# A four-layer decoder on one core: the first experts' down product transposed over 512 tokens, and norms begun inside the other experts stages

### What does this kernel compute?

```python
def body(out, inputs):              # layer 0, 8 experts, hidden 512
    e, gw, uw, dw = inputs
    ...
    h = jax.nn.silu(xf @ gw.T) * (xf @ uw.T)
    eo = h @ dw.T
    out = out + mask[:, None].astype(xf.dtype) * eo * mean_w
    return (out, None)
```

### Which lines change?

In the first experts stage the down weights and h are split into a high and a low fp32r part, the weights on GpSimd, h on ScalarE (high) and GpSimd (low). The down product becomes three fp32r products over 512 tokens with the weights stationary, so that its output is transposed. It runs three items behind the hidden products. ScalarE copies each finished bank to SBUF, TensorE turns it back into the same bank in four 128 x 128 transposes, and VectorE adds it to x two batches later. Buffers of this stage lie over those of the norm.

In the experts stages of layers 1 and 2 the norms of batches 0 and 1 for the stage behind are cut into pieces and issued between the items; in layer 2 the last two experts are taken batch by batch. Pieces that find no item left are issued after the last item. The stage behind then norms batches 2 and 3 only, one batch at a time. Layer 3's gamma and beta move from VectorE to ScalarE's copy of the turned tiles. In the masked cross attention the mask rows are stored through ScalarE's queue, and the third set of stacked operands is loaded earlier.

```diff
...
+DOUBLE_PIECES = 9
+def vector_double_piece(dve, ch, net, lo, hi, i):
...
-                lo, hi = (0,) + normed[0:2], normed
+            def norm(b):
+                lo, hi = b * QT, (b + 1) * QT
                 if page:
-                    vector_layernorm_of(dve, ch, net.x, n, lo[i], hi[i]).then_inc(sem("xn_ready"), 1)
-                    return
-                vector_double_norm(dve, ch, net, first, lo[i], hi[i])
-                tiles = n.xn[:, lo[i]:hi[i], :]
-                ch.link(dve.tensor_tensor(tiles, tiles, over(w("a3_g"), 1, hi[i] - lo[i]), ALU.mult))
-                dve.tensor_tensor(tiles, tiles, over(w("a3_b"), 1, hi[i] - lo[i]), ALU.add).then_inc(sem("xn_ready"), 1)
+                    ch.link(vector_layernorm_of(dve, ch, net.x, n, lo, hi))
+                else:
+                    for i in range(DOUBLE_PIECES):
+                        vector_double_piece(dve, ch, net, lo, hi, i)
+                dve.sem_inc(sem("xn_ready"), 1)
             def rotate(b):
                 for i, (name, hi, lo) in enumerate(sides):
@@ -765,15 +781,15 @@
                     dve.tensor_tensor(full[:, b % 2, i], turned[:, 0, :], turned[:, 1, :], ALU.add).then_inc(sem(f"{name}_full"), 1)
                     dve.wait_ge(sem(f"{name}_full"), b + 1)
-            norm(0)
-            norm(1)
-            if page:
-                rotate(0)
-            norm(2)
-            if page:
-                for b in range(1, B):
+            lead = early + 1 if early else 2
+            for b in range(early, lead):
+                norm(b)
+            for b in range(B):
+                if page:
                     rotate(b)
-            dve.wait_ge(sem("xn_ready"), 3)
+                if lead + b < B:
+                    norm(lead + b)
...
-                nc.scalar.copy(xnT[:, b * S:(b + 1) * S], ps[6 + b % 2][:]).then_inc(sem("xnT_ready"), 1)
+                at, bank = xnT[:, b * S:(b + 1) * S], ps[6 + b % 2][:]
+                if page:
+                    taken = nc.scalar.copy(at, bank)
+                else:
+                    taken = nc.scalar.activation(at, bank, ACT.Identity, scale=w("a3_g"), bias=w("a3_b"))
+                taken.then_inc(sem("xnT_ready"), 1)
...
+            low_queries(1)
+            load_stacks(2)
+            for b in range(2, B):
                 low_queries(b)
             for n in range(LAST):
                 values(n)
-                if n + 2 < LAST:
...
-            if k.masked:
-                sp.wait_ge(sem("mask_rows"), 1)
-                for i in range(mask_rows):
-                    part = k.mrows[0:HEADS, i]
-                    sp.dma_start(keys[:, :, MASKROW + i, :].rearrange("b h c -> h b c"), part).then_inc(net.stacked_sem[0], 16)
-                    sp.dma_start(net.rest_mask(MASKROW + i), part[:, :, KMAIN:KPAD]).then_inc(net.stacked_sem[0], 16)
...
+            def store_mask_rows():
+                for b in range(B):
+                    act.wait_ge(net.stacked_sem[b], net.stacked[b])
+                act.wait_ge(sem("mask_ready"), 1)
+                for i in range(mask_rows):
+                    part = k.mrows[0:HEADS, i]
+                    act.dma_start(keys[:, :, MASKROW + i, :].rearrange("b h c -> h b c"), part).then_inc(net.stacked_sem[0], 16)
+                    act.dma_start(net.rest_mask(MASKROW + i), part[:, :, KMAIN:KPAD]).then_inc(net.stacked_sem[0], 16)
...
+            if k.masked:
+                store_mask_rows()
...
-    pairs = [(e, b) for e in range(experts) for b in range(B)]
+    apart = experts - min(experts, 2) if ahead else experts
+    pairs = [(e, b) for e in range(apart) for b in range(B)]
+    pairs += [(e, b) for b in range(B) for e in range(apart, experts)]
     work = [(m, i) for m in range(len(pairs)) for i in range(tiles)]
+    pieces = DOUBLE_PIECES if norm_kind == "double" else PIECES
+    stretch = (experts - apart) * tiles
+    begin = apart * B * tiles + stretch + 2
     with nc.Block() as block:
...
+                b, piece = divmod(n - begin, max(stretch, pieces))
+                if 0 <= b < ahead and piece < pieces:
+                    norm_piece(b, piece)
+            done = max(0, len(work) - begin)
+            for b in range(ahead):
+                for piece in range(pieces):
+                    if b * max(stretch, pieces) + piece >= done:
+                        norm_piece(b, piece)
...
+class Turned:
+    def __init__(self, net, sb, tiles):
+        self.kinds, self.tiles = 2, tiles
+        self.wring = 2 * tiles
+        self.x_hi, self.x_lo = sb("x_hi", [P, B * S], F32R), sb("x_lo", [P, B * S], F32R)
+        self.w_hi, self.w_lo = sb("w_hi", [P, self.wring, 2 * P], F32R), sb("w_lo", [P, self.wring, 2 * P], F32R)
+        self.d_hi, self.d_lo = sb("d_hi", [P, self.wring, P], F32R), sb("d_lo", [P, self.wring, P], F32R)
+        self.h_hi, self.h_lo = sb("h_hi", [P, HRING, S], F32R), sb("h_lo", [P, HRING, S], F32R)
+        turned = net.xnT_all[:].rearrange("p (i q) -> p i q", q=S)
+        normed = net.n.xn[:].rearrange("p (i t) d -> p i (t d)", t=QT)
+        self.t, self.a = turned[:, 0:2], turned[:, 2:4]
+        self.h, self.y = normed[:, 0:RING], normed[:, RING]
+def cut_down(net, pool, k, name, i, e, before):
+    n, done = (e * k.tiles + i) % k.wring, before + i + 1
+    src = net.w(name.format(e))[:, i * P:(i + 1) * P]
+    if e >= 2:
+        pool.wait_ge(net.sem("h_used"), ((e - 1) * B - 1) * k.tiles + i + 1)
+    pool.tensor_copy(k.d_hi[:, n], src).then_inc(net.sem("d_hi_ready"), 1)
+    pool.wait_ge(net.sem("d_hi_ready"), done)
+    pool.tensor_tensor(k.d_lo[:, n], src, k.d_hi[:, n].bitcast(F32), ALU.subtract).then_inc(net.sem("d_ready"), 1)
+    pool.wait_ge(net.sem("d_ready"), done)
+def turned_block(net, k, names, experts):
+    nc, sem, ps, w = net.nc, net.sem, net.ps, net.w
+    first, down = names
+    tiles = k.tiles
+    pairs = [(e, b) for e in range(experts) for b in range(B)]
+    work = [(m, i) for m in range(len(pairs)) for i in range(tiles)]
+    with nc.Block() as block:
+        @block.gpsimd
+        def _(pool):
+            for i in range(tiles):
+                cut_down(net, pool, k, down, i, 0, 0)
+            for n, (m, i) in enumerate(work):
+                e, b = pairs[m]
+                pool.wait_ge(sem("h_high"), n + 1)
+                nc.gpsimd.tensor_tensor(k.h_lo[:, n % HRING], k.h[:, n % RING], k.h_hi[:, n % HRING].bitcast(F32), ALU.subtract).then_inc(sem("h_parts"), 1)
+                at = b * tiles + i - 3
+                if e + 1 < experts and at % 3 == 0 and 0 <= at // 3 < tiles:
+                    cut_weight(net, pool, k, first, tiles, e + 1, at // 3, e * tiles)
+                    cut_down(net, pool, k, down, at // 3, e + 1, (e + 1) * tiles)
+            pool.wait_ge(sem("h_parts"), len(work))
+        @block.vector
+        def _(dve):
+            ch = Chain(dve, sem("dve_chain"))
+            def add_expert(m):
+                e, b = pairs[m]
+                x = x_of(net, b)
+                dve.wait_ge(sem("turned"), m + 1)
+                if m >= B:
+                    dve.wait_ge(sem("x_added"), m - B + 1)
+                y = ps[6 + m % 2][:].rearrange("p (t d) -> p t d", t=QT)
+                for t in range(QT):
+                    last = dve.scalar_tensor_tensor(x[:, t, :], y[:, t, :], net.coef[:, t, b, e:e + 1], x[:, t, :], ALU.mult, ALU.add)
+                last.then_inc(sem("x_added"), 1)
+            for n, (m, i) in enumerate(work):
+                g, u = ps[n % RING], ps[3 + n % RING]
+                dve.wait_ge(sem("act_done"), n + 1)
+                if n >= RING:
+                    dve.wait_ge(sem("h_parts"), n - RING + 1)
+                dve.wait_ge(sem("up_done"), n + 1)
+                ch.link(dve.scalar_tensor_tensor(k.a[:, n % 2], k.t[:, n % 2], 1.0, g[:], ALU.add, ALU.mult))
+                dve.scalar_tensor_tensor(k.h[:, n % RING], u[:], 0.5, k.a[:, n % 2], ALU.mult, ALU.mult).then_inc(sem("h_ready"), 1)
+                if i == 1 and m >= 2:
+                    add_expert(m - 2)
+            add_expert(len(pairs) - 2)
+            add_expert(len(pairs) - 1)
+            dve.wait_ge(sem("x_added"), len(pairs))
+        @block.scalar
+        def _(act):
+            def high(n):
+                act.wait_ge(sem("h_ready"), n + 1)
+                if n >= HRING:
+                    act.wait_ge(sem("h_used"), n - HRING + 1)
+                nc.scalar.copy(k.h_hi[:, n % HRING], k.h[:, n % RING]).then_inc(sem("h_high"), 1)
+            def take_output(m):
+                act.wait_ge(sem("h_used"), tiles * (m + 1))
+                if m >= 1:
+                    act.wait_ge(sem("turned"), m)
+                nc.scalar.copy(k.y, ps[6 + m % 2][:]).then_inc(sem("y_taken"), 1)
+            for n, (m, i) in enumerate(work):
+                act.wait_ge(sem("gate_done"), n + 1)
+                if n >= 2:
+                    act.wait_ge(sem("h_ready"), n - 1)
```

(155 more changed lines are left out.)

12 lines of the change are left out of this document (7 added, 5 removed).

### What does the profiler show before the change?

The page is one execution under the profiler, slowest core; times in us unless marked ns, Lnnn a source line. Parts: engine busy times, 40 slices in busy tenths (PEclk is TensorE's granted clock), DMA queues, the critical chain, the costliest instruction groups (busy, mean ns, idle before and its releaser), DMA issues. The chain is left out here.

```text
span 2497.0 us, 36481 instructions
## 1 busy us (share of the span) xinstructions
PE 2065.9 (83%) x12192; PEld 1383.8 (55%) x12216; DVE 1664.6 (67%) x4206; ACT 1048.7 (42%) x2330; POOL 552.1 (22%) x909
## 2 busy tenths in 40 slices
PE   7697999987998797557775898499499979999888
PEld 3354788874555455223332455388234438777777
DVE  5576677776765575559998465455688956666655
ACT  2354222222664453255552344422257744444433
POOL 0342111102110430138884421010211010000010
PEclk8698899996997799679997699699679989999989
DMA  8320000004110420000001420000321110000000
GB/s 332 97 60 21 1 1 1 1 1 127 52 43 20 116 60 1 1 0 1 0 1 56 105 47 21 1 1 1 130 67 48 38 43 1 1 1 1 1 1 18
DMA packets 60073, 94.75 MB, mean 38 GB/s; under 512 B 11312, under 2 KB 33136, under 8 KB 58736
## 3 DMA queue, kind: packets, MB, share of 16 engines
q1 hardware_dynamic: 29792, 55.57, 6.6%
q0 software_dynamic: 29952, 36.45, 6.0%
q10 hardware_dynamic: 144, 0.39, 0.1%
HBM read 65.63 MB, written 31.29 MB: 39 GB/s over the span
## 5 line engine op out<-in xcount | busy, mean ns | idle before, releaser
L986 DVE TENSOR_REDUCE m<-banks 128x1 f32<-128x512 f32 (+3 forms) x512 | 272.5, 584 | 90.4 <-PE banks L1150 49.3
L2635 PEld LDWEIGHTS banks<-w_ffn,eh 128*128 128x128 f32 x2144 | 280.1, 191 | 21.2
L2635 PE MATMUL banks<-w_ffn,eh 128*128 128x128 f32 x2144 | 281.7, 275 | 0.0
L1118 ACT ACTIVATE p<-banks 128x512 f32<-128x512 f32 (+3 forms) x512 | 233.7, 522 | 93.2 <-PE banks L1196 54.2
L1421 DVE TENSOR_REDUCE m<-banks 128x2 f32<-128x308 f32 x384 | 165.8, 475 | 148.8 <-PE banks L1713 80.9
L2623 PE MATMUL banks<-x_hi,w_hi 128*128 128x512 f32 x472 | 210.7, 446 | 17.4 <-PEq L332 17.4
L1148 PE MATMUL banks<-K,Qf 32*128 32x512 f32 (+2 forms) x512 | 179.4, 501 | 16.3 <-PEq L332 11.2
L2625 PE MATMUL banks<-x_hi,w_lo 128*128 128x512 f32 x472 | 188.1, 399 | 0.0
L2624 PE MATMUL banks<-x_lo,w_hi 128*128 128x512 f32 x472 | 188.1, 398 | 0.0
L2605 ACT ACTIVATE et<-banks 128x512 f32<-128x512 f32 x140 | 83.7, 598 | 244.8 <-PE banks L2625 244.8
L3019 PE MATMUL banks<-hc,w_start 128*128 128x512 f32 x256 | 126.2, 615 | 45.6 <-POOL hc L2955 45.6
(11 more groups left out here) (424 smaller groups left out, 4358.9 us busy)
## 6 DMA issues: line engine op xcount, KB each, us to landing
Qf<-stack_q_plain POOLq DMA_DIRECT2D x48, 256.0 KB, 3.0
Qf<-stack_q_masked POOLq DMA_DIRECT2D x32, 256.0 KB, 3.0
K<-stack_k_self POOLq DMA_DIRECT2D x32, 256.0 KB, 3.1
w_ffn<-ffn_dram SPq DMA_DIRECT2D x1, 6144.0 KB, 35.3
stack_q_plain<-q_hi SPq DMA_DIRECT2D x24, 256.0 KB, 3.0
stack_q_masked<-q_hi SPq DMA_DIRECT2D x16, 256.0 KB, 3.0
stack_k_self<-k_hi SPq DMA_DIRECT2D x16, 256.0 KB, 3.6
K<-stack_k_ctx POOLq DMA_DIRECT2D x48, 80.0 KB, 2.7
```

Source lines behind the costliest of these rows:

```text
L986: ins = dve.reduce_max(k.m[:, t, h:h + 1], bank[:, 0:(t + 1) * P if k.kind == "page" else S], AX)
L1118: nc.scalar.activation(k.p[:, x % PBUFS, q0:S], score_banks[x % 3][:, q0:S], ACT.Exp).then_inc(sem("exp_done"), 1)
L2635: last = pe.matmul(bank[:, t * P:(t + 1) * P], k.h[:, n % RING, t * P:(t + 1) * P], w(down.format(e))[:, i * P:(i + 1) * P], start=(i == 0 ...
```

### What were the times without the change?

| what | value |
|---|---|
| time, median of 3 runs | 2511.35 us (2510.97 to 2511.70) |
| time of the profiled execution | 2498.77 us |
| its span in the profile | 2497.0 us |
| mean granted TensorE clock | 0.887 |
| TensorE busy | 2065.9 us (83%) |
| VectorE busy | 1664.6 us (67%) |
| ScalarE busy | 1048.7 us (42%) |
| GpSimd busy | 552.1 us (22%) |
| from 300 to 400 us, inside the first experts stage | TensorE busy 100.00, VectorE 71.34, ScalarE 26.36, GpSimd 10.81, granted clock 1.00 |

### What was expected?

It took TensorE to set the first experts stage's pace and VectorE's norms to hold TensorE up behind layer 2's experts; gains of 6, 10, 2 and 4 us sum to 22 off, predicting 2489 us, range 2474 to 2508.

### Faster or slower?

Run time went down by 1.5%.

| | before | changed |
|---|---|---|
| time, median of 4 runs each | 2511.16 us | 2471.82 us |
| lowest to highest | 2508.03 to 2511.70 | 2469.25 to 2477.13 |
| ratio, 95% interval | | 0.9849 (0.9830 to 0.9867) |
| profiled execution / its span | 2498.77 / 2497.0 us | 2471.69 / 2469.6 us |
| mean granted TensorE clock | 0.887 | 0.885 |

The change is 39 us faster by these runs, but the two traces differ by only 27 us. The runs of the kernel before in this table lie high: 33 further runs of it took 2493.6 to 2515.6 us, median 2502.5, and longer the lower their mean granted clock was (2493.6 us at 0.888, 2515.6 us at 0.878). Timed again beside such runs, the change has a ratio of 0.9872 (0.9844 to 0.9900), 29 us between the medians.

A forecast was written before the change was run, and what follows sets the result against it.

The forecast's parts named there:

- 6 in the first experts stage: First experts stage: 10 us off from TensorE's pace, about 4 us given back by the longer tail, net 6 us gained.
- 10 behind layer 2's experts: Behind layer 2's experts: 15 us less as norms leave VectorE's path, 5 us more before the last addition; net 10 us.
- 2 behind layer 1's: Layer 1's norms, begun early in the same way as layer 2's, were to give 2 us.
- 4 in the cross attention: Masked cross attention: the earlier loads and mask rows were to give some 4 us.
- the pace's 10 us: First experts stage: an item falls from 2.27 to about 2.17 to 2.20 us, 0.08 less, 10 us over 128 items.
- The prices: First experts stage: eight fp32 passes (0.81 us) become three fp32r products (0.69), transposes 0.10; 0.09 switch loss once in four items.
- The longer tail: End of the first experts stage: cast, subtraction, product, copy and transposes give back about 4 us.
- busy almost without a break: Behind layer 2's experts: VectorE is busy almost without a break with three double norms, and TensorE waits for them.
- The fear that GpSimd: First experts stage: GpSimd or the cast chain falls behind, item 2.5 us, 30 us more, 2525 us total; slower had chance 0.10.
- 1.65 forecast: First experts stage: GpSimd, with its 1.27 us subtraction and the weight cuts, comes to about 1.65 us an item, under TensorE's pace.

### Why the prediction had the direction right and the size too small

The change is worth about 29 us between the medians of its second timing (ratio 0.9872, 0.9844 to 0.9900), and three parts of it 7 to 14 us each, which undoing them one at a time showed: TensorE's pace in the first experts stage (2.16 us an item instead of 2.27), norms taken off the path behind layer 2's experts (34.3 us from the last addition to the next scores instead of 53.6), and TensorE's waits for stacked queries in the masked cross attention (2.6 us instead of 15.9). With the first experts stage put back alone its stage took 351.8 us against 340.5; without the early norms layer 2's stage took 201.6 us against 189.5; with the old start of the cross attention its three stages took 14.4 us more, and that start alone made the kernel before 11 us faster (ratio 0.9955, 0.9939 to 0.9972). With all three put back the kernel was 6 us slower than before (1.0024, 1.0008 to 1.0040), so there is no fourth gain of that size. At one mean granted clock, 0.885, a fit through 82 runs puts the change at 29.5 us and the three parts at 13, 9 and 13.

The prediction summed 22 us: 6 in the first experts stage, 10 behind layer 2's experts, 2 behind layer 1's and 4 in the cross attention. The step that failed is the size put on three terms, whose mechanisms were right. The cross attention's 4 us, which nothing had been read for, were 7 to 14; the pace's 10 us were 14.7; the 10 behind layer 2's experts were 13.8. A further 10 us of the measured 39 lie in the level of the kernel before and not in the change. Term by term:

- The pace of the first experts stage was under-read. It was put at 0.08 us an item, 10 us; it is 0.115 us, 14.7 us over 128 items. The prices were right: three fp32r products for eight fp32 passes, 0.69 against 0.81 us, and 0.09 us for the switch between the two kinds, paid once in four items. Nine products at 0.228, 0.10 for transposes and 0.02 for the switch make 2.17 us an item (2.16 measured), a saving of 0.10; the prediction widened this to 2.20 and carried 0.08 on. Over 128 items the 0.035 us between 0.08 and 0.115 are 4.5.
- The longer tail, priced at 4 us, took 3.2 (from the last hidden product's start to the end of the last addition, 7.5 us instead of 4.3). Net, this stage gave 11.3 to 11.5 us and not 6.
- The stage behind it was left out of the sum. Layer 1's attention norm was split into one batch at a time in the same change, and with the old experts stage in front the stretch was 351.8 and 352.9 us against 346.1 before: about 6 us lost. So the two stages together gained 5.6 us (346.1 to 340.5), close to the 6 that were forecast, by luck: one error hides the other. The low parts of the keys of batches 1, 2 and 3 (start us, duration) came 36.3, 43.3 and 48.3 us behind the end of the last addition (551.08) before and 35.4, 48.5 and 55.1 us behind it (538.71) after; in the new order the norm of batch 3 stands between the work of batches 1 and 2:

```profile
587.35 1.27 POOL L788 TENSOR_TENSOR k_lo<-full,k_hi 128x512 fp32r<-128x512 f32 x1
...
594.40 1.26 POOL L788 TENSOR_TENSOR k_lo<-full,k_hi 128x512 fp32r<-128x512 f32 x1
...
599.36 1.25 POOL L788 TENSOR_TENSOR k_lo<-full,k_hi 128x512 fp32r<-128x512 f32 x1
```

```profile
574.09 1.26 POOL L804 TENSOR_TENSOR k_lo<-full,k_hi 128x512 fp32r<-128x512 f32 x1
...
587.24 1.26 POOL L804 TENSOR_TENSOR k_lo<-full,k_hi 128x512 fp32r<-128x512 f32 x1
...
593.77 1.25 POOL L804 TENSOR_TENSOR k_lo<-full,k_hi 128x512 fp32r<-128x512 f32 x1
```

- Behind layer 2's experts 10 us were forecast (15 off, 5 back for the pieces left over before the last addition). The stage gave 13.8 (19.3 off, 5.5 back), of which 12 are the norms begun early. VectorE was not busy almost without a break in all of that stretch, as the prediction read it, but 32.6 us in 53; with the change it is 19.5 in 34. The step was right and its size a little low.
- Layer 1's experts were put at 2 us. The norms begun early gave nothing there (45.8 us with them, 45.1 without): what is saved behind the last addition (11.1 us instead of 15.3), the leftover pieces before it take (34.7 instead of 29.9).
- The cross attention's new order was priced at 4 us without a row. It is 7 to 14 us: put back alone it cost 14.4 us by its stages and 13 at equal clock, and alone in the kernel before it gave 8.6 by stages and 7 at equal clock. The trace of before had the number: TensorE waited 15.9 us for the stacked queries, and with the change 2.6. This was the term of the sum that was furthest off.
- The fear that GpSimd, at 81 us busy in 100, would fall behind TensorE did not come true: GpSimd took 1.75 us an item (1.65 forecast) under TensorE's 2.16, TensorE had no idle time from the first down product to the last hidden product, and GpSimd waited 51 us in it for ScalarE's casts.

The rest of the distance to the measured 39 us is the level of the kernel before. The prediction subtracted from its median of 2511.35 us, which 33 later runs (2493.6 to 2515.6, median 2502.5) show to be a high one; its own trace spanned 2497.0 us. What the runs of 2508 to 2512 us spent more is not shown: neither their traces nor their clocks are on record. A lower clock could do it (of the later runs, those of 2512 to 2516 us had 0.878 and 0.879). A stage in which it can lie is shown by two other traces: self attention 1, with the same instructions, took 209.2 us in the kernel with the old cross start and 195.6 us in the changed kernel timed again. The windows give the length, the busy us of TensorE, weight loads, VectorE, ScalarE and GpSimd, then the granted clock:

```profile
598.10:807.30 209.20, 195.99 (x1728) 114.56 (x1728) 135.57 (x373) 112.69 (x292) 19.47 (x44) 0.79 0.17 52
```

```profile
594.90:790.50 195.60, 179.19 (x1728) 108.93 (x1728) 135.49 (x373) 112.42 (x292) 19.50 (x44) 0.89 0.19 55
```

The granted clock, a mean of stretches at 2.4 and at 1.2 GHz, was 0.79 in the one and 0.89 in the other, while the busy times of VectorE, ScalarE and GpSimd agree within 0.3 us.

### What carries over to other kernels?

Where TensorE sets the pace and fp32 passes stand between fp32r products, price the passes, their replacement and the switch from starts to starts, and multiply before rounding: 0.115 us an item was 14.7 us here. A wait that the page already names, such as 15.9 us of TensorE waiting for one load, is the first thing to price in a change that moves that load. Splitting serial work into pieces gains only where other work hides the pieces: two norms begun between the items gave 12 us in layer 2, nothing in layer 1's short stage, and norming one batch at a time in the open cost 6 us.

### What was not expected of the hardware?

GpSimd held up short VectorE instructions, and yet not the long ones of the new stage. In the kernel before, two products of 128 x 4 with both operands in SBUF took 1.16 and 1.26 us, in place of 0.16, and each ended within 0.02 us of the GpSimd subtraction that was running:

```profile
1769.15 1.28 POOL L788 TENSOR_TENSOR q_lo<-full,q_hi 128x512 fp32r<-128x512 f32 x1 [13.05 <-ACT q_hi L827]
1769.29 1.16 DVE L680 TENSOR_TENSOR sq<-rstd 128x4 f32<-128x4 f32 x1
...
1770.86 1.26 POOL L788 TENSOR_TENSOR k_lo<-full,k_hi 128x512 fp32r<-128x512 f32 x1 [0.43 <-ACT k_hi L827]
1770.88 1.26 DVE L680 TENSOR_TENSOR sq<-rstd 128x4 f32<-128x4 f32 x1
```

In the first experts stage VectorE's second product, one operand in PSUM and one in SBUF, kept its time beside a GpSimd that was busy 81 us in 100 (before, then changed; ns min/median/max):

```profile
L2584 DVE SCALAR_TENSOR_TENSOR eh<-banks,ea x140: 690/692/693, 260.7 to 999.5; 128x512 f32<-128x512 f32 x140
```

```profile
L2791 DVE SCALAR_TENSOR_TENSOR xn<-banks,xnT_all x128: 691/691/694, 259.8 to 532.4; 128x512 f32<-128x512 f32 x128
```

The Trainium skill's page "GPSIMD Engine Reference", section "Specifications", says that the SBUF interfaces are shared with VectorE, with contention for VectorE instructions in a 2-port performance mode or with two SBUF inputs. Both pairs of rows agree with it. Two SBUF inputs are not the only case here: a short instruction with one was held as well, 1.09 us in place of 0.17 beside a GpSimd subtraction that ended at 571.94 us; no row shows in which mode it ran:

```profile
570.68 1.26 POOL L788 TENSOR_TENSOR k_lo<-full,k_hi 128x512 fp32r<-128x512 f32 x1
...
570.87 1.09 DVE L371 TENSOR_SCALAR var<-aggr 128x8 f32<-128x8 f32 x1
```
